# Two split chunks and two whole chunks of each four, one bias matmul, and all weights loaded early, in a three-layer graph kernel

**Profiler page.** The page is one execution under the profiler, slowest core; times in us unless marked ns, Lnnn a source line. Parts: engine busy times, 40 slices in busy tenths (PEclk is TensorE's granted clock), DMA queues, the critical chain, the costliest instruction groups (busy, mean ns, idle before and its releaser), DMA issues.

```text
span 3793.8 us, 73413 instructions
## 1 busy us (share of the span) xinstructions
PE 3006.4 (79%) x9918; PEld 1716.5 (45%) x9919; DVE 2239.3 (59%) x5684; ACT 2397.9 (63%) x3266; POOL 2552.6 (67%) x2561
## 2 busy tenths in 40 slices
PE   1218898888888878887878888867888888888888
PEld 1214454545445444444444444434545455455454
DVE  7745565656555456666555555645556555655655
ACT  5626676666666556666666666645666666666665
POOL 7937777777777577766666666627766666666662
PEclk9999999999999989999999999988999999999999
DMA  3077777777777678776767677747776666766663
GB/s 121 0 257 229 233 237 234 232 237 233 237 233 235 190 225 240 236 213 208 219 212 226 211 219 213 215 135 221 228 207 198 200 201 201 210 194 204 204 201 110
DMA packets 357027, 783.25 MB, mean 206 GB/s; under 512 B 137423, under 2 KB 137552, under 8 KB 356260
## 3 DMA queue, kind: packets, MB, share of 16 engines
q0 software_dynamic: 199680, 654.47, 58.0%
q10 hardware_dynamic: 55808, 102.78, 7.7%
q1 hardware_dynamic: 100772, 19.61, 2.8%
HBM read 725.25 MB, written 51.38 MB: 205 GB/s over the span
## 4 chain that ended last, share of the span: by engine, by line
issue 27%; POOL 16%; DVE 13%; PE 11%; ACT 11%; ACTq 10%; DVEq 9%; DMA 3%; POOLq 0%
POOL rows L378 13%; ACT hi_ps L533 7%; DVE part_lo L781 6%; DVEq L785 4%; POOL rows L263 4%; ACTq L225 3%; PE agg_ps L923 3%; PE agg_ps L920 2%; DVE onehot L775 2%; ACT part_hi L530 2%; PE agg_ps L921 2%; PE prod_ps L868 2%; DMA rows<-table,src_slot 2%; DVE onehot_next L792 1%; PE prod_ps L872 1%
## 5 line engine op out<-in xcount | busy, mean ns | idle before, releaser
L378 POOL DMA_INDIRECT rows<-table,src_slot x2496 | 2370.6, 950 | 1161.8 <-issue 856.8
L533 ACT ACTIVATE hi_ps<-rows 128x512 fp32r<-128x512 f32 x1872 | 1070.7, 593 | 1064.9 <-DVE part_lo L781 404.8
L781 DVE TENSOR_TENSOR part_lo<-rows,hi_ps 128x512 fp32r<-128x512 f32 x1872 | 1225.7, 682 | 463.7 <-ACT hi_ps L533 435.8
L920 PE MATMUL agg_ps<-part_hi,onehot 128*128 128x512 f32 x1872 | 918.4, 491 | 552.3 <-DVE part_lo L781 551.8
L530 ACT ACTIVATE part_hi<-rows 128x1536 fp32r<-128x1536 f32 x624 | 916.7, 1469 | 0.0
L775 DVE TENSOR_SCALAR onehot<-window,dst_rel 128x128 fp32r<-128x128 bf16 x1872 | 440.0, 303 | 745.4 <-issue 694.7
L920 PEld LDWEIGHTS agg_ps<-part_hi,onehot 128*128 128x128 f32 x1872 | 380.2, 203 | 907.6 <-issue 844.3
L921 PE MATMUL agg_ps<-part_lo,onehot 128*128 128x512 f32 x1872 | 788.0, 421 | 0.0
L923 PE MATMUL agg_ps<-rows,whole_hot 128*128 128x512 f32 x1248 | 687.7, 634 | 0.0
L921 PEld LDWEIGHTS agg_ps<-part_lo,onehot 128*128 128x128 f32 x1872 | 384.5, 205 | 111.8 <-issue 49.1
L868 PE MATMUL prod_ps<-weight_a,aggT 128*128 128x512 f32 x784 | 362.4, 605 | 1.2 <-ACT aggT L423 1.2
(11 more groups left out here) (109 smaller groups left out, 1976.0 us busy)
## 6 DMA issues: line engine op xcount, KB each, us to landing
rows<-table,src_slot POOLq DMA_INDIRECT x2496, 3.8
mine<-table ACTq DMA_DIRECT2D x147, 256.0 KB, 4.4
table<-z ACTq DMA_DIRECT2D x98, 256.0 KB, 4.6
pair<-x_rows ACTq DMA_DIRECT2D x49, 256.0 KB, 4.9
y_rows<-z ACTq DMA_DIRECT2D x49, 256.0 KB
src_slot<-src_cols SPq DMA_DIRECT2D x632, 2.0 KB, 3.3
rows<-x_rows SPq DMA_DIRECT2D x3, 2048.0 KB, 17.7
table<-rows ACTq DMA_DIRECT2D x3, 2048.0 KB, 17.3
```

Source lines behind the costliest of these rows:

```text
L378: pool.indirect_dma_start(rows[:, s, c * D:(c + 1) * D], None, table[layer], bass.IndirectOffsetOnAxis(ap=src_slot[:, s, c:c + 1], axis=0))\
L533: act.activation(hi_ps[:, (s * PAIRED + c) % HI_BANKS, :], rows[:, s, c * D:(c + 1) * D], ACT.Copy).then_inc(hi_ps_made, 1)
L781: dve.tensor_tensor(part_lo[:, s % SPLIT, c * D:(c + 1) * D], rows[:, s, c * D:(c + 1) * D], hi_ps[:, (s * PAIRED + c) % HI_BANKS, :], ALU ...
L920: pe.matmul(to, hot, part_hi[:, q, c * D:(c + 1) * D], start=False, stop=False)
```

**Timings so far.**

| | before |
|---|---|
| time, median of 3 | 3794.04 us (3790.89 to 3798.29) |
| profiled execution, its own time | 3795.64 us |
| its span | 3793.8 us |
| PE busy | 3006.4 us (79%) |
| DVE busy | 2239.3 us (59%) |
| ACT busy | 2397.9 us (63%) |
| POOL busy | 2552.6 us (67%) |
| PE busy and granted clock, 300 to 1440 us (layer 0, mostly) | 992.17 of 1140 us, 0.95 |
| the same, 1560 to 2600 us (layer 1, mostly) | 820.78 of 1040 us, 0.92 |
| the same, 2720 to 3760 us (layer 2) | 898.18 of 1040 us, 0.93 |

**Computes.**

```python
def _gcn_layer(x, W, b, src, dst, n_nodes):
    h = x @ W
    deg = segment_sum(ones, dst) + SELF_LOOP_W
    dinv = rsqrt(deg)
    msgs = h[src] * (dinv[src] * dinv[dst])[:, None]
    agg = segment_sum(msgs, dst) + h * (SELF_LOOP_W * dinv * dinv)[:, None]
    return agg + b

x = layernorm(x + relu(gcn(relu(gcn(x, W1, b1)), W2, b2)))
agg = segment_sum((x @ W_l.T + b_l)[src], dst)
x = layernorm(x + agg / maximum(deg, 1)[:, None] + x @ W_r.T)
```

**Change tried.** Of each group's four chunks, two are split and two are multiplied whole. ScalarE makes the wide high copy after both copies in PSUM. The bias of layers 0 and 1, a float32 matmul with a row of ones, becomes one fp32r matmul over 33 rows, of which row 0 holds the bias rounded to fp32r and row 32 the rest of it; VectorE makes these rows in the setup, before it scales the pieces of x. The weights of layer 2 get their own place (the staging buffer of the setup) and are loaded behind those of layers 0 and 1; its bias is loaded in the setup.

```diff
-PAIRED = 3
+PAIRED = 2
+LOW_ROW = 32
...
+        weight_l = stage[:, 0:KD, :]
+        weight_r = stage[:, KD:2 * KD, :]
         bias = sb("bias", [P, D], fp32)
-        ones = sb("ones", [1, P], fp32)
+        ones = sb("ones", [LOW_ROW + 1, P], fp32r)
+        bias_pair = sb("bias_pair", [LOW_ROW + 1, 2, D], fp32r)
...
             sp.wait_ge(counted, 1)
             sp.wait_ge(rel_made, 1)
-            sp.dma_start(bias[0:1, :], b1).then_inc(bias_loaded[0], 16)
+            sp.dma_start(bias[:, :], bl.to_broadcast([P, D])).then_inc(bias_loaded, 16)
+            for row in (0, LOW_ROW):
+                sp.dma_start(pair[row:row + 1, 0, :], b1).then_inc(bias_rows_loaded, 16)
+                sp.dma_start(pair[row:row + 1, 1, :], b2).then_inc(bias_rows_loaded, 16)
...
             sp.dma_start(weight_b[:, :, :], w2.rearrange("(k p) n -> p k n", p=P)).then_inc(weights_loaded[1], 16)
+            sp.dma_start(weight_l, wl.rearrange("(k p) n -> p k n", p=P)).then_inc(weights_loaded[2], 16)
+            sp.dma_start(weight_r, wr.rearrange("(k p) n -> p k n", p=P)).then_inc(weights_loaded[2], 16)
...
-                if layer == 1:
-
-                    sp.wait_ge(prod_done[0], TILES)
-                    sp.dma_start(bias[0:1, :], b2).then_inc(bias_loaded[1], 16)
-                    sp.dma_start(weight_a[:, :, :], wl.rearrange("(k p) n -> p k n", p=P))\
-                      .then_inc(weights_loaded[2], 16)
-                if layer == 2:
-
-                    sp.wait_ge(prod_done[1], TILES)
-                    sp.dma_start(bias[:, :], bl.to_broadcast([P, D])).then_inc(bias_loaded[2], 16)
-                    sp.dma_start(weight_b[:, :, :], wr.rearrange("(k p) n -> p k n", p=P))\
-                      .then_inc(weights_loaded[2], 16)
...
                             for c in range(PAIRED):
-                                if c == HI_BANKS:
-                                    act.activation(part_hi[:, s % SPLIT, :], rows[:, s, 0:PAIRED * D],
-                                                   ACT.Copy).then_inc(hi_made, 1)
                                 act.wait_ge(lo_made, pieces_done + (s * PAIRED + c + 1))
                                 act.activation(hi_ps[:, (s * PAIRED + c) % HI_BANKS, :], rows[:, s, c * D:(c + 1) * D],
                                                ACT.Copy).then_inc(hi_ps_made, 1)
+                                if c == HI_BANKS - 1:
+                                    act.activation(part_hi[:, s % SPLIT, :], rows[:, s, 0:PAIRED * D],
+                                                   ACT.Copy).then_inc(hi_made, 1)
...
+            zero_row = window[0:LOW_ROW + 1, 0:P].rearrange("p (o n) -> p o n", o=1).to_broadcast([LOW_ROW + 1, 2 * KD, P])
+            link(dve.tensor_scalar(bias_pair[:, :, :].rearrange("p l (k n) -> p (l k) n", n=P), zero_row, 0.0, None, ALU.is_lt))
+            link(dve.tensor_scalar(ones[:, :], window[0:LOW_ROW + 1, 0:P], 0.0, None, ALU.is_ge))
+            dve.wait_ge(bias_rows_loaded, 64)
+            dve.tensor_copy(bias_pair[0:1, :, :], pair[0:1, :, :]).then_inc(bias_pair_made, 1)
+            low = slice(LOW_ROW, LOW_ROW + 1)
+            link(dve.tensor_copy(bias_pair[low, :, :], pair[low, :, :]))
+            dve.tensor_tensor(bias_pair[low, :, :], pair[low, :, :], bias_pair[low, :, :], ALU.subtract)\
+               .then_inc(bias_pair_made, 1)
...
-                weight = [weight_a, weight_b, weight_a][layer]
+                weight = [weight_a, weight_b, weight_l][layer]
...
                     if layer < 2:
 
-                        pe.matmul(to, ones[:, :], bias[0:1, :], start=True, stop=False)
+                        pe.matmul(to, ones[:, :], bias_pair[:, layer, :], start=True, stop=False)
...
-                            last = pe.matmul(to, pair[:, 1, j * P:(j + 1) * P], weight_b[:, j, :], start=False,
+                            last = pe.matmul(to, pair[:, 1, j * P:(j + 1) * P], weight_r[:, j, :], start=False,
                                              stop=(j == KD - 1))
```

More of the change, by code:

```diff
@@ L174, in gnn_program @@
         own_weights_made = sem("own_weights_made")
-        bias_loaded = [sem(f"bias_loaded{n}") for n in range(3)]
+        bias_rows_loaded = sem("bias_rows_loaded")
+        bias_loaded = sem("bias_loaded")
+        bias_pair_made = sem("bias_pair_made")
         table_stored = [sem(f"table_stored{n}") for n in range(4)]
@@ L347, in _ @@
             pool.memset(unit[:, :], 1.0).then_inc(consts_made, 1)
-            pool.memset(ones[:, :], 1.0).then_inc(consts_made, 1)
             pool.memset(ident[:, :], 0.0).then_inc(consts_made, 1)
             pool.memset(twice[:, :], 0.0).then_inc(consts_made, 1)
-            pool.wait_ge(consts_made, 7)
+            pool.wait_ge(consts_made, 6)
             for m, v in ((ident, 1.0), (twice, SELF_LOOP_W)):
@@ L385, in _ @@
         def _(act):
-            act.wait_ge(consts_made, 9)
+            act.wait_ge(consts_made, 8)
             with act.Fori(0, COLS // (2 * COUNT)) as i:
@@ L506, in _ @@
                 if layer == 1:
+                    act.wait_ge(bias_pair_made, 2)
                     act.dma_start(pair[:, 0, :], x[0:P, :]).then_inc(pair_loaded, 16)
@@ L602, in _ @@
             dve.tensor_copy(dst_rel[:, :], dst_c).then_inc(digits_made, 1)
-            dve.wait_ge(consts_made, 9)
+            dve.wait_ge(consts_made, 8)
             dve.wait_ge(digits_made, 2)
@@ L757, in _ @@
                     for j in range(KD):
-                        block_j = weight_b[:, j, j * P:(j + 1) * P]
+                        block_j = weight_r[:, j, j * P:(j + 1) * P]
                         dve.tensor_tensor(block_j, block_j, ident[:, :], ALU.add).then_inc(own_weights_made, 1)
-                    dve.wait_ge(bias_loaded[2], 16)
+                    dve.wait_ge(bias_loaded, 16)
                 dve.reg_mov(seen, 0)
@@ L825, in _ @@
         def _(pe):
-            pe.wait_ge(consts_made, 9)
+            pe.wait_ge(consts_made, 8)
             wide_zeros = zeros[:, :].rearrange("p (o n) -> p o n", o=1).to_broadcast([P, KD, P])
@@ L927, in _ @@
                     pe.wait_ge(weights_loaded[layer], 16)
-                    pe.wait_ge(bias_loaded[layer], 16)
+                    pe.wait_ge(bias_pair_made, 2)
                 else:
```

**Forecast.** GpSimd's gather pace, behind it TensorE, was taken as the bound. Layer 0 at 0 to -15, layer 1 -60, layer 2 -30, early weights some -10 and setup +3 gave about -99 us: 3,695 us, between 3,610 and 3,790.

**Outcome.** The kernel now needs 7.4% less time.

The changed kernel takes 3512.39 us (median of 4, 3511.13 to 3514.82) against 3794.01 us (3790.89 to 3798.29): ratio 0.9258, 95% interval 0.9242 to 0.9274, or 281.6 us less.

A forecast was written before the change was run, and what follows sets the result against it.

The forecast's parts named there:

- The pace of the gathers on GpSimd bounds the kernel: GpSimd: 2496 gathers need about 3,120 us; at most some of the 305.0 us it waited for TensorE can come back.
- VectorE loses a subtraction, ScalarE a copy and a third of its wide copy: Per group: VectorE loses one subtraction in three (425 us), ScalarE one copy of 593 ns and a third of its wide copy.
- TensorE gets 240 us more work: TensorE: 768 chunks turned whole add 300 us, one-pass bias saves 61 us; some 240 us more, about 80 a layer.
- most of its roughly 120 us: Layer 1: TensorE, 79% busy, takes the extra work; most of its roughly 120 us of GpSimd waits go, -60 us.
- about 1,100 us of work at full clock against some 1,230 us now: Layer 2: TensorE becomes the limit, with about 1,100 us of work against some 1,230 us now, -30 us.
- Fewer waits, fewer slow stretches, a higher clock: TensorE: fewer waits for VectorE mean fewer slow stretches; the granted clock of 0.92 to 0.95 should rise.
- The borders between layers: Start of layer 2: the early weights take some 10 us off; nothing was forecast for the border before layer 1.
- The setup: Before the first gather: the bias rows add 3 us.
- layer 0: Gathers of layer 0: already near the gathers' pace, 0 to -15 us.
- The way to the other side: Layers 0 and 2: TensorE's clock stays, slots wait for it, half of 240 us lands; near 3,900 us; slower 0.13.

**Why the prediction was wrong, though the side was right.**

The main cause is the third hand-over from ScalarE to VectorE in a group of four chunks. Each split chunk is copied by ScalarE into one of two PSUM banks and subtracted from there by VectorE. With three split chunks the third copy must wait until VectorE's first subtraction frees a bank, and VectorE's third subtraction, and the register work behind it, for that copy; with two, each chunk has its bank. Restored alone in the changed kernel (the third chunk's parts made in the old way, but unused, TensorE's work unchanged), the third hand-over brought the time from 3512.39 to 3730.07 us, about 218 of the 281.6 us; the other 64 are what the bias and weight changes bring while three chunks are split (3727.09 us with them alone). With the same busy load restored on both engines and only two hand-overs the kernel took 3517.13 us. What the third hand-over cost is time of VectorE in which nothing ran: its "issue" time (time in which it waited for nothing that the profile shows, part of it its register and branch instructions for the next group) was 350 us in layer 1 with the third hand-over and 197 us with the loads alone. The split change alone, on the kernel before, brought 269 us of the 281.6.

Point by point:

- **The pace of the gathers on GpSimd bounds the kernel, and at most some of its 305 us of waiting for TensorE can come back: right in the main.** A gather of 950 ns and 0.30 us of issue gives 1,040 us for 832 of them. Layers 1 and 2 gathered in 1161.7 and 1183.3 us before and in 1042.3 and 1060.8 us after, and GpSimd's waits for TensorE fell from 305.0 to 33.9 us. The gathers became 243.4 us shorter; I had counted on about a third of the 305. Another 40.3 us came from the borders between layers, which that bound did not cover.
- **VectorE loses a subtraction, ScalarE a copy and a third of its wide copy: the engines were right, the kind of cost was not seen.** 424.5 us of subtractions put back on VectorE cost 3 us (3515.44), the copies put back on ScalarE 3 us (3515.74), both 5 us. What those subtractions overlap is VectorE's own register work. What counts is how much of that work is left uncovered: in a dense stretch a group took 4.22 us with three hand-overs, and 2.57 us with as many subtractions but two hand-overs. In the kernel before, the rows that show it are VectorE's: in layer 1 it was busy for 688 us and in "issue" for another 362 us of 1161.7, which is 5.05 us of its own per group where the gathers' pace is 5.0. I read that VectorE was busy or issuing nearly throughout, and did not ask which part of the issue time would go. The waits between the two engines are a poor guide: of VectorE's 435.8 us of waiting for copies only some 100 us fell in layers 1 and 2, where the time was lost, and after the change it waited 676.3 us for them. That VectorE's sequencer doesn't do this register work ahead while a copy is outstanding is shown by its records: with the third hand-over the work began 0.14 to 0.17 us after the end of the third copy in all 624 groups, and with two hand-overs and an additional subtraction it began 0.43 to 1.75 us before the last subtraction. The Trainium skill (Perfetto Trace Analysis, Sequencer Loop) describes a sequencer that reads instructions in turn, pushes engine work into a queue and executes control instructions itself. The trace agrees on the turn; but the Trainium skill lets the pushed instruction do the waiting, and by that alone the register work could have run during the wait for the third copy. Here it did not, in any group, and the measurement decides.
- **TensorE gets 240 us more work, and the gain is limited by it: the work was right, its price wrong. This is the step that failed.** It set layer 1 at -60 us (measured -119.4) and layer 2 at -30 us (measured -122.5). For layer 1, "most of its roughly 120 us" of waiting was to go, and only half of it was booked. For layer 2 I had "about 1,100 us of work at full clock against some 1,230 us now", which is 130 us of room, and booked 30 of it; the prediction gives no reason for the other 100. From the first gather of layer 2 to the end the changed kernel took 1117.3 us (3509.7 less 2392.4), with TensorE busy for 1087.6 of them, so its 1,100 us were well counted, and its clock was 1.00 in the middle of that layer. The added work filled time in which TensorE had waited for low parts (551.8 us before; after, 36.8 us for low parts and 127.4 us for high parts). Two kernels show what it cost while ScalarE and VectorE hand over three chunks: TensorE's 300 us of additional work changed the time from 3727.09 to 3730.07 us. With two hand-overs no run takes the added work away; there GpSimd waited 33.9 us for TensorE in all, so little of the added work can have been paid in the gathers.
- **Fewer waits, fewer slow stretches, a higher clock: right, as a consequence.** The granted clock rose from 0.939 to 0.985. By itself it does not bring the time: with the third hand-over restored it was 0.971 at 3730 us, and with three chunks multiplied in parts as well 0.946 at 3727 us. A matmul after 4.66 us of idleness was recorded with 0.79 us in place of 0.39 to 0.40. The Trainium skill (TensorE: Matmul & The Clock Gate, What's actually happening) has a clock at half rate after idleness and full after activity; the trace agrees.
- **The borders between layers: under-counted.** The early weights and bias were to bring 10 us. The two gaps shrank by 6.4 and 33.9 us. With the split alone they were 28.7 and 35.0 us against 29.7 and 62.8 before, so 27.8 us of the second gap come from the split. That the last tiles of layer 1 then drain without a backlog is my reading. The early loads brought the other 5.4 and 6.1 us.
- **The setup (+2.9 us for +3) and layer 0 (-1.5 us): right.** Layer 0 has no normalisation on VectorE, and gathered in 1043 to 1045 us in every kernel that was run, with three hand-overs or two.
- **The way to the other side (TensorE the limit in layers 0 and 2, 3,900 us): did not come.** TensorE comes to its limit in layer 2 (busy 998.8 of 1,000 us in its middle), but that layer's gathers take only 18 us more than layer 1's (1060.8 and 1042.3).

**What stays open.** How the third hand-over would do with a third PSUM bank was not tried (the kernel's PSUM tiles already take eight banks of 512 columns), so the runs show what a third hand-over over two banks costs, and not whether the number of hand-overs or the missing bank is to blame. The bias and weight changes alone, with three chunks split, gained 65 us, 64 of them in the gathers of layer 2, though no matmul of that layer changed. VectorE pauses once per eight groups, with no wait that the profile shows; in the middle of that layer the pauses were 3.4 to 5.0 us where they had been 6.3 to 7.8. Some 2.8 us in each of 26 rounds is of the size of the 64 us. What makes and shortens these pauses wasn't tried. On top of the split these changes are worth only 10 us, so little of the outcome hangs on it.

**What to carry to other kernels.**

Where two engines pass pieces through a small ring of buffers and wait for each other, count the hand-overs per step against the ring, and add an engine's "issue" time to its busy time before calling it free: here VectorE was busy for 59% of the span, and yet its own time per group was as long as the gathers' pace. Moving work out of such a loop to an engine that mostly waits for it may cost little, even if that engine is the busiest on the page: put its added work against the idle time that ends with the loop, and give a reason for every microsecond of room that you don't book. To find out whether it is load or coupling, add the load back without the wait.

**What the runs showed of the hardware that was not expected.**

- A 128x512 subtraction of 680 ns and, on another engine, a 614 ns copy and 428 ns of a wider one, all added to each of 624 groups, lengthened the kernel by 5 us in total.
- VectorE's register work behind a group's subtractions never began before the copy that the last of its waits was for had ended (0.14 to 0.17 us behind it in all 624 groups with three hand-overs). In a dense stretch 1.37 us of it stood uncovered in a group with three hand-overs, and none with two and an additional subtraction.
- TensorE was busy in 998.83 of 1,000 us in the middle of layer 2 at a granted clock of 1.00. The kernel before had 0.93 there, with less work per group (two of its three split chunks at 0.46 us each stayed, and the third became a whole one at 0.85 us); more work went with a faster clock.
